# A new fixed order of every engine's pieces, and the first loads in order of need

**Profiler page.** The page is one execution under the profiler, slowest core; times in us unless marked ns, Lnnn a source line. Parts: engine busy times, 40 slices in busy tenths (PEclk is TensorE's granted clock), DMA queues, the critical chain, the costliest instruction groups (busy, mean ns, idle before and its releaser), DMA issues.

```text
span 1064.3 us, 30572 instructions; the slowest of 8 cores (1054.5 to 1064.3 us)
## 1 busy us (share of the span) xinstructions
PE 946.5 (89%) x11104; PEld 715.8 (67%) x11104; DVE 824.3 (77%) x2053; ACT 843.0 (79%) x1936; POOL 487.3 (46%) x463
## 2 busy tenths in 40 slices
PE   2889999999999999999877679999999999999995
PEld 1667767777777677777654457777767777777674
DVE  2788888888888889888724497787877987878782
ACT  2588898989888989889832368888879888888874
POOL 5454636545545545454500154444534544544330
PEclk9999999999999999999988789999989999999896
DMA  8310130040041022022200040040130220310100
GB/s 244 93 29 3 36 87 2 2 119 4 3 102 20 2 63 61 2 61 62 81 1 1 0 116 7 2 121 2 51 72 2 61 62 2 102 21 2 17 7 8
DMA packets 65475, 46.10 MB, mean 43 GB/s; under 512 B 52016, under 2 KB 53808, under 8 KB 65072
## 3 DMA queue, kind: packets, MB, share of 16 engines
q1 hardware_dynamic: 65328, 44.15, 16.3%
HBM read 37.67 MB, written 0.18 MB: 36 GB/s over the span
## 4 chain that ended last, share of the span: by engine, by line
PE 63%; ACT 11%; issue 11%; DVE 11%; DMA 1%; POOL 1%; SPq 1%; DVEq 0%; ACTq 0%; POOLq 0%
PE psum L559 13%; PE psum L597 6%; PE psum L423 6%; PE psum L584 5%; PE psum L433 5%; PE psum L483 4%; PE psum L639 4%; PE psum L486 4%; PE psum L484 3%; ACT squares L854 3%; PE psum L666 2%; PE psum L517 2%; ACT band L835 2%; DVE q_terms L1115 2%; DMA wqk<-w_qk_dram 1%
## 5 line engine op out<-in xcount | busy, mean ns | idle before, releaser
L1351 POOL TENSOR_TENSOR probs<-probs,inv_sum 128x512 f32<-128x512 f32 (+1 forms) x96 | 89.8, 935 | 331.8 <-DVE inv_sum L1076 331.8
L559 PE MATMUL psum<-khat,q_rotated 128*32 128x256 f32 x2608 | 169.0, 389 | 11.8 <-issue 11.8
L483 PE MATMUL psum<-xs,wqk_split 128*128 128x256 f32 (+2 forms) x384 | 123.8, 322 | 28.2 <-ACT xs L784 21.3
L1359 POOL TENSOR_TENSOR k_rotated<-k_terms 128x512 f32<-128x512 f32 (+2 forms) x96 | 107.0, 1115 | 78.3 <-DVE k_terms L1115 78.3
L1366 POOL TENSOR_TENSOR q_rotated<-q_terms 128x512 f32<-128x512 f32 (+2 forms) x96 | 106.9, 1113 | 69.2 <-DVE q_terms L1115 68.9
L559 PEld LDWEIGHTS psum<-khat,q_rotated 128*32 128x32 f32 x2608 | 82.5, 111 | 71.2 <-issue 30.6
L1115 DVE SCALAR_TENSOR_TENSOR k_terms<-psum,vecs,rotary 128x512 f32<-128x512 f32 (+2 forms) x192 | 118.0, 656 | 4.1 <-ACT squares L854 3.9
L1344 POOL TENSOR_TENSOR probs<-probs,inv_q 128x512 f32<-128x512 f32 (+1 forms) x96 | 89.8, 935 | 66.7 <-DVE probs L1106 66.0
L1115 DVE SCALAR_TENSOR_TENSOR q_terms<-psum,vecs,rotary 128x512 f32<-128x512 f32 (+2 forms) x192 | 117.9, 655 | 0.0
L486 PE MATMUL psum<-xs,wqk_split 128*128 128x256 f32 (+2 forms) x384 | 113.1, 294 | 5.3 <-DVE xs L1037 5.3
L820 ACT ACTIVATE band<-probs_t 32x256 f32<-32x256 f32 (+1 forms) x288 | 109.4, 380 | 9.6 <-DVE probs_t L1085 5.5
(11 more groups left out here) (136 smaller groups left out, 2052.5 us busy)
## 6 DMA issues: line engine op xcount, KB each, us to landing
wqk<-w_qk_dram SPq DMA_DIRECT2D x48, 256.0 KB, 5.9
wv<-w_v_dram SPq DMA_DIRECT2D x12, 512.0 KB, 6.0
wo<-w_o_dram SPq DMA_DIRECT2D x12, 512.0 KB, 4.9
khat<-khat SPq DMA_DIRECT2D x48, 128.0 KB, 3.2
rotary<-rot_dram SPq DMA_DIRECT2D x2, 2048.0 KB, 12.1
w<-w_dram SPq DMA_DIRECT2D x12, 341.0 KB, 5.5
w<-w_dram SPq DMA_DIRECT2D x12, 192.0 KB, 6.0
V<-mask_dram SPq DMA_DIRECT2D x1, 768.0 KB, 6.2
```

Source lines behind the costliest of these rows:

```text
L483: mm(out, high, xs[:, 0, 0:TOK[n]], start=True, stop=False)
L559: last = mm(bank[WIN * q:WIN * (q + 1), j * width:(j + 1) * width], qr[:, ab, WIN * i:WIN * (i + 1)], khat[:, gw, ab, :, WIN * i:WIN * (i ...
```

**Old kernel.**

- time, median of 3 runs: 1065.83 us
- profiled execution, slowest core: span 1064.3 us (cores from 1054.5 to 1064.3)
- TensorE matmuls: 946.5 us busy, 89%
- ScalarE: 843.0 us, 79%
- VectorE: 824.3 us, 77%
- GpSimd: 487.3 us, 46%
- chain that ended last: PE 63%, ACT 11%, issue 11%, DVE 11%, DMA 1%
- mean granted clock, by core: 0.951 to 0.958

**Task.**

```python
x = x + 0.5 * stack(layernorm(x))
x = x + attention(layernorm(x))        # softmax(q (k Wa)^T) (v Wb), one head of 128
x = x + 0.5 * stack(layernorm(x))

def stack(x):                          # 6 layers, 16 heads of 64, windows of 32
    for i in range(6):
        x = attn_layer(shift_tokens(x), Wqkv[i], q_scale[i], k_scale[i], Wo[i]) + x
        x = ffn_layer(shift_tokens(x), ln_g[i], ln_b[i], W1[i], b1[i], W2[i], b2[i]) + x
    return x
# shift_tokens: the upper 64 features are taken from the token before
# attn_layer: l2-normed q and k, rotary with a scale, each window looks at itself and the window
#             before it, mask, softmax, times v, times Wo
# ffn_layer: layer norm, W1 + b1, a * gelu(gate), W2 + b2
```

**Patch.** Every engine's `body` has a new list. No piece is added or dropped, and each keeps its waits; `emit` calls the body a step earlier and a step later, as the offsets are larger. The loads at the beginning are reordered, `consts_in` covers only the four small constants, and the rotary table (in two halves), the masks and the attention weights have counts of their own, waited for where they are first used. The masks land in another buffer (`heads_out`), the waits for casts and for cleared buffers move into the first pieces that need them, and the first step's input is made ahead of the body, after the first weight part is split instead of after all six.

```diff
-        mask_in = v_flat[:, 0:MASKS, :]
+        mask_in = heads_out[:].rearrange("p i s -> p (i s)").rearrange("p (i s) -> p i s", s=S)[:, 0:MASKS, :]
...
-            for n in range(steps.start - 2, steps.stop + 3):
+            for n in range(steps.start - 3, steps.stop + 4):
                 body(n, GROUPS * n, unit, step)
...
             for dst, src in ((X[:], x_t), (row_sel[:].rearrange("p q m -> p (q m)"), spread_sel)):
                 sp.dma_start(dst, src).then_inc(state_in, 16)
-            for dst, src in ((vecs[:], vec), (head_sel[:], sel), (identity[:], ident), (mask_in, mask),
-                             (role[:], roles), (attn_w[:].rearrange("p a m -> p (a m)"), a_w)):
+            load_layer(0, 0)
+            for dst, src in ((identity[:], ident), (head_sel[:], sel), (vecs[:], vec), (role[:], roles)):
                 sp.dma_start(dst, src).then_inc(consts_in, 16)
-            sp.dma_start(rotary[:], rot).then_inc(consts_in, 16)
-            for part in (0, 1, V_LOAD, 2, 3, O_LOAD, UP_LOAD, DOWN_LOAD):
+            load_layer(0, 1)
+            sp.dma_start(rotary[:, :, 0:CT], rot[:, :, 0:CT]).then_inc(rot_half_in[0], 16)
+            sp.dma_start(mask_in, mask).then_inc(masks_in, 16)
+            for part in (V_LOAD, 2, 3, O_LOAD, UP_LOAD, DOWN_LOAD):
                 load_layer(0, part)
+            sp.dma_start(rotary[:, :, CT:S], rot[:, :, CT:S]).then_inc(rot_half_in[1], 16)
+            sp.dma_start(attn_w[:].rearrange("p a m -> p (a m)"), a_w).then_inc(attn_w_in, 16)
...
             def body(n, u, unit, step):        # TensorE: the whole new list
+                unit(some_values, u - 8, 0)
+                unit(heads, u - 10)
+                unit(lengths, u - 7)
+                unit(keys, u - 6)
+                unit(scores, u - 8)
+                unit(project_heads, u - 10)
+                unit(queries, u - 6)
+                unit(some_values, u - 8, 1)
+                unit(spread_keys, u - 7)
+                unit(heads, u - 9)
+                unit(lengths, u - 6)
+                unit(some_values, u - 7, 0)
+                unit(project_heads, u - 9)
+                unit(mask_scores, u - 7)
+                unit(scores, u - 7)
+                step(centre, n - 3)
+                unit(spread_keys, u - 6)
+                unit(some_values, u - 7, 1)
+                step(variance, n - 3)
+                unit(keys, u - 5)
+                unit(queries, u - 5)
+                unit(heads, u - 8)
+                step(spread_rstd, n - 3)
+                unit(lengths, u - 5)
+                unit(mask_scores, u - 6)
+                unit(scores, u - 6)
+                step(gates, n - 3)
+                step(ups, n - 3)
+                unit(mask_scores, u - 5)
+                step(down, n - 3)
+                unit(spread_keys, u - 5)
+                unit(project_heads, u - 8)
+                unit(keys, u - 4)
+                unit(queries, u - 4)
+                unit(heads, u - 7)
+                unit(lengths, u - 4)
+                unit(mask_scores, u - 4)
+                unit(keys, u - 3)
+                unit(scores, u - 5)
+                unit(project_heads, u - 7)
+                unit(queries, u - 3)
+                unit(spread_keys, u - 4)
...
             layer_norm(0)
             pe.wait_ge(consts_in, CONSTS)
-            pe.wait_ge(consts_cast, CASTS)
-            pe.wait_ge(cleared, CLEARED)
             emit(body, 0)
...
             def body(n, u, unit, step):        # ScalarE, around the next step's input
+                step(affine, n - 2)
+                unit(guess_lengths, u - 1)
+                step(gates, n - 2)
+                unit(place_own, u - 3)
+                step(next_input, n)
+                unit(exponentials, u - 2)
...
             layer_norm(0)
-            act.wait_ge(consts_in, CONSTS)
-            for part in SPLIT_ORDER:
-                split_high(0, part)
+            split_high(0, SPLIT_ORDER[0])
             act.wait_ge(n_done, 1)
             shift_in(0)
-            act.wait_ge(cleared, CLEARED)
+            for part in SPLIT_ORDER[1:]:
+                split_high(0, part)
+            act.wait_ge(consts_in, CONSTS)
             emit(body, 0)
...
             def terms(w, dst, src, which):     # VectorE
                 n = w // GROUPS
+                if n < 2 and w % GROUPS == 0:
+                    dve.wait_ge(rot_half_in[n], 16)
...
             def body(n, u, unit, step):        # VectorE, around the next step's input
+                step(hide, n - 2)
+                unit(subtract_max, u - 2)
+                step(finish, n - 2)
+                unit(queries_by_token, u - 1)
+                unit(place_own, u - 3)
+                unit(normalise_keys, u - 1)
+                step(next_low_input, n)
+                unit(sum_rows, u - 2)
...
             layer_norm(0)
+            low_input(0)
             dve.wait_ge(consts_in, CONSTS)
             v.tensor_copy(identity16[:], identity[:]).then_inc(consts_cast, 1)
+            dve.wait_ge(masks_in, 16)
             v.tensor_copy(mask16[:], mask_in).then_inc(consts_cast, 1)
...
-            dve.wait_ge(cleared, CLEARED)
             emit(body, 0)
```

More of the change, by code:

```diff
@@ L255, in macaron @@
         wo_in, wff_in = ([sem(f"{w}_in{side}") for side in range(2)] for w in ("wo", "wff"))
-        rot_in = sem("rot_in")
+        rot_in, rot_half_in = sem("rot_in"), [sem(f"rot_half_in{i}") for i in range(2)]
+        masks_in, attn_w_in = sem("masks_in"), sem("attn_w_in")
         past_in = [sem(f"past_in{g}") for g in range(GROUPS)]
@@ L286, in macaron @@
         block = ctx.enter_context(nc.Block())
-        STATES, CONSTS, CASTS, CONSTS_SET, CLEARED = 2 * 16, 7 * 16, 5, 4, 3
+        STATES, CONSTS, CASTS, CONSTS_SET, CLEARED = 2 * 16, 4 * 16, 5, 4, 3
         def has(g, back, prev, cur):
@@ L394, in body @@
             def body(n, u, unit, step):
[L396 to L403, removed]
+                step(next_rotary, n - 3)
+                unit(keep_past_keys, u + 12)
+                unit(keep_past_keys, u + 9)
+                unit(load_parts, u + 10)
+                unit(keep_past_keys, u + 10)
+                unit(load_parts, u + 7)
+                unit(keep_past_keys, u + 15)
+                unit(load_parts, u + 13)
             emit(body, 0)
@@ L447, in attention @@
                 z = Z[:, 1:1 + S]
+                pe.wait_ge(attn_w_in, 16)
                 mm(psum[:, 0, :], wk_, z, start=True, stop=True).then_inc(a_k, 1)
@@ L541, in mask_scores @@
                 m = w // GROUPS
+                if w < 2:
+                    pe.wait_ge(consts_cast, CASTS)
                 need(pe, shifted, w - 1)
@@ L567, in heads @@
                 m, gw = divmod(w, GROUPS)
+                if w == 0:
+                    pe.wait_ge(cleared, CLEARED)
                 pe.wait_ge(placed, 2 * (w + 1))
@@ L604, in centre @@
                 t, col, before = TOK[m], CORE_COL[m], Z_mid[:, START[m]:START[m] + TOK[m]]
+                if m == 0:
+                    pe.wait_ge(consts_cast, CASTS)
                 pe.wait_ge(z_mid_set, m + 1)
@@ L670, in body @@
             def body(n, u, unit, step):
[L672 to L710, removed]
@@ L711, in body @@
-                unit(keys, u + 3)
-                unit(heads, u)
-                unit(lengths, u + 3)
+                unit(some_values, u - 8, 0)
[8 more added lines that the diff above has]
+                unit(heads, u - 9)
@@ L815, in place_own @@
                 m = w // GROUPS
+                if w == 0:
+                    act.wait_ge(cleared, CLEARED)
                 act.wait_ge(transposed, w + 1)
@@ L924, in body @@
             def body(n, u, unit, step):
[L926 to L971, removed]
+                unit(place_keys, u - 5)
+                unit(save_values, u - 7)
+                unit(guess_lengths, u - 4)
@@ new lines, in body @@
+                unit(place_own, u - 6)
+                unit(square_keys, u - 3)
+                unit(place_past, u - 6)
+                unit(split_weights, u - 4)
+                unit(exponentials, u - 5)
+                unit(square_queries, u - 3)
+                unit(place_keys, u - 4)
+                unit(some_values, u - 4, 0)
+                unit(save_values, u - 6)
+                unit(guess_lengths, u - 3)
+                unit(square_keys, u - 2)
+                unit(place_own, u - 5)
@@ new lines, in body @@
+                unit(place_past, u - 5)
+                unit(square_queries, u - 2)
+                unit(some_values, u - 4, 1)
+                unit(exponentials, u - 4)
+                unit(split_weights, u - 3)
+                unit(save_values, u - 5)
+                unit(place_keys, u - 3)
+                unit(guess_lengths, u - 2)
+                unit(place_own, u - 4)
+                unit(some_values, u - 3, 0)
+                unit(split_weights, u - 2)
+                step(keep_centred, n - 2)
@@ new lines, in body @@
```

(134 more changed lines are left out.)

**After the run.** The kernel needs nearly the same time, 0.39% more.

The changed kernel takes 1069.8 us against 1065.8 us: ratio 1.0039, 95% interval 1.0027 to 1.0052. It is slower by 0.4%, where 1.5% faster was forecast. Times are medians and ratios compare the fast executions alone (in some executions the cores of one die show a lower granted clock and a longer time), so a ratio can differ a little from the quotient of two medians.

A forecast was written before the change was run, and what follows sets the result against it. Loads were taken to bound the beginning and TensorE the body of either stack. 1065.8 us less 8 us at the start and 8 us at the hand-overs gave about 1050 us, 8 times in 10 between 1033 and 1063 us.

The forecast's parts named there:

- The start gives 8 us: At the beginning, waiting for loads: first projection starts near 14.5 us instead of 24.65 us, taking 8 us off the chain.
- 10 us won and 2 us given back: At the beginning: first projection 10 us sooner; VectorE's remaining casts and later weight groups give back some 2 us.
- The hand-over from one step to the next gives 8 us: In the body: a 0.97 us head projection fills each wait for input; 8 us counted of about 20 us over 22 hand-overs.
- TensorE bounds the body: In either stack's body: TensorE busy 428.49 of 450 and 376.14 of 400 us, leaving at most about 45 us idle.
- The way to the other side: Per step: reordered engines wait once more, 0.7 us in each of 24 steps, about 1075 us; slower by over 0.2%: 0.12.

**Why the prediction was wrong.**

The main cause: the new order starts most of VectorE's copies while a GpSimd operation runs, such a copy lasts until that operation is over, and this costs more than the change gains. In the profile the 192 copies of keys go from 394 to 840 ns each and the 96 copies of probabilities from 262 to 437 ns, 102 us of VectorE's time in all, and VectorE becomes the busiest engine of the body (429.86 of 450 us, TensorE 420.39). With the key copies alone written as one-element sums, a form that takes nearly the same time beside a GpSimd operation (586 ns) as without one (565 ns), and the new order untouched, the kernel took 1022.18 us instead of 1069.8 us. The same rewriting in the kernel before made it slower, 1074.22 us against 1065.32 us. So the gain of 47.6 us is the stretch taken away, and not a better form of copy. The new loads have no part in the stretch: with them alone, under the old lists, the key copies took 395 ns.

Point by point:

- *The start gives 8 us.* The total was right. The first projection starts at 13.95 us instead of 24.65 us, and with the new loads under the old lists the kernel took 1057.75 us against 1066.55 us, 8.8 us less. That it is 10 us won and 2 us given back is not shown: in the run of the loads alone the first projection began 8.1 us sooner, at 16.53 us.

- *The hand-over from one step to the next gives 8 us*, as TensorE waits less for the next step's input. The waits shrank nearly as forecast: behind the first 50 us they fell from 15.9 + 4.0 us to 8.4 + 4.6 us, 6.9 us less (under the old lists with the new loads they stayed at 16.0 + 4.0 us). But the sum took them for time won, and the five lists together cost 12 us (1069.8 against 1057.75 us).

- *TensorE bounds the body, so an order has only TensorE's idle time to win.* This is the step that failed. It put what the order does to the length of VectorE's own pieces at nothing, without a reason. In the stretch from 60 to 510 us VectorE had been busy 391.45 us, 37 us less than TensorE; the longer copies brought it to 429.86 us, and it became the limit.

- *The way to the other side was one more wait of 0.7 us per step, 1075 us.* The side was right and the time near, but by luck, as the mechanism was not. Most of the cost is no wait between engines: it stands in the busy column, as longer operations. TensorE did come to wait 26.3 us for the key copies, but behind their length: with the one-element sums this wait was 5.1 us.

- *The new order is worth something.* With the key copies out of GpSimd's way the new lists and loads took 1022.18 us, 35.6 us less than the new loads under the old lists, with their copies. A new order was thus worth more than the forecast 8 us. Whether it wins by the shorter hand-overs, and how much of it belongs to which engine's list, is not shown.

How the overlap comes about is read from the timeline. In the old list the copies stand in front of the row sums, and in a unit read at 316 us GpSimd is idle beside them: 0.81 us a pair. In the new list the sums stand in front in three of four units. Their end releases GpSimd's normalisation of the probabilities, which runs for 1.04 us, and the pair that starts 0.15 us later takes 1.60 us: the first copy takes 1172 ns, ending about 0.3 us after GpSimd does, the second 418 ns.

Over the whole trace of the changed kernel 130 of the 192 key copies begin while GpSimd runs, 70 of them beside that normalisation and most others beside the rotation of queries or the splitting of weights. These 130 take 1066 ns on average, and each ends 0.14 to 0.29 us after the GpSimd operation; the other 62 take 366 ns. In the kernel before 42 begin so, and the other 150 take 366 ns as well. GpSimd waits in its turn: of its 96 rotations of keys, the 48 that begin while a VectorE copy runs take 1252 ns, the others 1113 ns. Its busy time rose from 487.3 to 504.5 us with the change and was 490.2 us with the one-element sums.

The Trainium skill, in "SBUF — State Buffer", section "Who interferes with whom", says that a copy in a 2-port mode and a GpSimd operation exclude each other for the whole instruction, and that a `tensor_reduce` on trn2 takes no part in this. The trace agrees with both: the copies that begin beside GpSimd end just behind it, GpSimd's operations that begin beside a copy are longer, and the reduction took 581 ns in the new order and 585 ns in the old. In which mode the copies ran stands in no row.

Putting the copies back in front of the sums is not a full cure: three of four units so changed in the new order gave 1063.28 us, as VectorE then waited 38.7 us, where the changed kernel waited 1.9 us, for probabilities that GpSimd got to later. The opposite swap in the old order cost 62 us, with 41.7 us more on the copies, and with the sums waiting 73.0 us for ScalarE instead of 20.5 us. How the 62 us divide between the two stays open.

**What to carry to other kernels.**

Before reordering a VectorE list, look at what the piece ahead of each copy releases. If it is a GpSimd operation, as with the row sums here, the copy behind it can start just when that operation does: 1.60 us for a pair instead of 0.81 us. After a reordering, compare the mean duration of each group first, and the waits second; a group whose count and shape are the same and whose mean has doubled shows where to look, and what ran beside it shows why. A slower form that GpSimd does not delay (581 ns) can win where the copy is delayed (840 ns on average, 47.6 us of the kernel's time), and lost 8.9 us here where the copy was hardly delayed (394 ns): try it in the order that is to be kept.

**What the runs showed of the hardware.**

- The key copy of 32 partitions by up to 512 elements took between 279 and 1507 ns in the changed kernel (255 to 905 ns with the loads alone). As a one-element sum it took 364 to 678 ns in the same order.
- GpSimd pays too: its rotation of the keys took 1182 ns in the changed kernel, 1115 ns before, and 1116 ns once the key copies were sums.
- VectorE's other large operations kept their durations in the new order: the rotary products 656 to 660 ns (655 to 656 ns before), the row sums 611 ns (617 ns), the transposes 632 ns (636 ns).
- 50.0 us less of VectorE's busy time gave 47.6 us of time, while TensorE was still busy 88% of the span in the changed kernel. The engine with the largest share on the page's first line, 88% against VectorE's 86%, was thus not the one whose time the kernel followed.
